# A graph, attention and expert layer on one core: two opening stages in one, and another order of gathers, adds and weight loads in the experts

**Trace summary.** The page is one execution under the profiler, slowest core; times in us unless marked ns, Lnnn a source line. Parts: engine busy times, 40 slices in busy tenths (PEclk is TensorE's granted clock), DMA queues, the critical chain, the costliest instruction groups (busy, mean ns, idle before and its releaser), DMA issues. The chain is left out here.

```text
span 6073.2 us, 86394 instructions
## 1 busy us (share of the span) xinstructions
PE 4404.4 (73%) x20831; PEld 3240.0 (53%) x20831; DVE 3263.1 (54%) x8933; ACT 2788.6 (46%) x8556; POOL 3514.6 (58%) x3659
## 2 busy tenths in 40 slices
PE   7288888888888888646666666666655256988997
PEld 4266666666666667534444444444444144656665
DVE  3377767777777777745454555554544463222222
ACT  2276666767666777334444444433333121222222
POOL 0377777777777775047777777777777201333332
PEclk9699988999989999768787877777777658999999
DMA  4688888888888886345555555556665333111111
GB/s 161 175 244 237 238 238 242 243 240 245 240 238 243 244 242 188 105 127 141 142 141 141 142 142 141 139 148 167 167 167 158 108 98 137 44 44 43 44 45 33
DMA packets 689328, 975.28 MB, mean 161 GB/s; under 512 B 390218, under 2 KB 482216, under 8 KB 688606
## 3 DMA queue, kind: packets, MB, share of 16 engines
q0 software_dynamic: 228304, 716.77, 41.3%
q1 hardware_dynamic: 459998, 252.19, 15.0%
q10 hardware_dynamic: 560, 1.05, 0.0%
HBM read 899.62 MB, written 64.56 MB: 159 GB/s over the span
## 5 line engine op out<-in xcount | busy, mean ns | idle before, releaser
L806 POOL DMA_INDIRECT walk_ring<-s_h,walk_index x3320 | 3195.7, 963 | 1354.7 <-issue 931.4
L967 PE MATMUL walk_pM<-walk_ring,walk_hit 128*128 128x262 f32 (+1 forms) x9960 | 2774.3, 432 | 12.3 <-ACT walk_ring L831 7.6
L967 PEld LDWEIGHTS walk_pM<-walk_ring,walk_hit 128*128 128x128 f32 x9960 | 2037.1, 212 | 417.5 <-issue 71.0
L831 ACT ACTIVATE walk_ring<-walk_ring 128x128 f32<-128x128 f32 (+1 forms) x6640 | 2134.3, 414 | 5.4
L1197 DVE TENSOR_TENSOR acc<-walk_pM,acc 128x520 f32 (+1 forms) x1494 | 833.3, 558 | 591.6 <-PE walk_pM L967 570.5
L821 ACT ACTIVATE walk_ring<-walk_gap 128x40 f32<-128x40 f32 (+1 forms) x249 | 54.1, 258 | 1907.8 <-DVE walk_gap L1159 1907.8
L871 PE MATMUL walk_pC<-all_ident,walk_best 128*84 128x128 f32 (+1 forms) x166 | 62.2, 375 | 1063.4 <-DVE walk_best L1115 965.5
L871 PEld LDWEIGHTS walk_pC<-all_ident,walk_best 128*84 128x84 f32 (+1 forms) x166 | 20.7, 125 | 1125.8 <-issue 1125.8
L1164 DVE TENSOR_TENSOR walk_hit<-walk_pK,walk_meta 128x512 f32<-128x512 f32 x830 | 560.8, 676 | 12.1 <-PE walk_pM L967 0.5
L1897 ACT ACTIVATE expert_hT<-expert_pG,expert_b 128x128 f32<-128x128 f32 x840 | 228.3, 382 | 724.4 <-PE expert_pG L1967 724.3
L1115 DVE TENSOR_TENSOR walk_best<-walk_ring,walk_dt 128x40 f32<-128x40 f32 (+1 forms) x249 | 47.1, 216 | 861.3 <-DMA walk_ring<-s_h,walk_index 861.3
(11 more groups left out here) (308 smaller groups left out, 4031.9 us busy)
## 6 DMA issues: line engine op xcount, KB each, us to landing
walk_hitT<-s_places SPq DMA_DIRECT2D x166, 640.0 KB, 6.6
walk_ring<-s_h,walk_index POOLq DMA_INDIRECT x3320
expert_w<-in_fw_dram SPq DMA_DIRECT2D x16, 1024.0 KB, 13.1
walk_goal<-walk_target SPq DMA_DIRECT2D x830, 6.0 KB
walk_goal<-walk_target SPq DMA_DIRECT2D x830, 1.5 KB
walk_xk<-s_xT SPq DMA_DIRECT2D x98, 128.0 KB, 2.7
walk_resets<-s_resets SPq DMA_DIRECT2D x415, 20.0 KB
s_h<-node_h_out SPq DMA_DIRECT2D x7, 1056.0 KB, 4.3
```

The lines of the kernel that those rows point to most:

```text
L806: pool.indirect_dma_start(ring[:, r % RS, t, :], None, table, bass.IndirectOffsetOnAxis(ap=index[:, r % TS, t:t + 1], axis=0)).then_inc(ro ...
L831: last = nc.scalar.activation(row, row, ACT.Copy, scale=ring[:, r % RS, t, at + FH:at + FH + 1])
L967: last = nc.tensor.matmul(pM[:, b, a, 0:WIDE], hit[:, (r * CGROUPS + g) % HBUF, t % GROUP, :], ring[:, r % RS, t, a * HALF_ROW:a * HALF_RO ...
```

**Old kernel.**

| what | value |
|---|---|
| profiled execution, its own time | 6074.89 us |
| its span | 6073.2 us |
| PE busy | 4404.4 us (73%) |
| POOL busy | 3514.6 us (58%) |
| DVE busy | 3263.1 us (54%) |
| ACT busy | 2788.6 us (46%) |
| mean granted TensorE clock | 0.846 of full speed |

**Computes.**

```python
xn = layernorm(x)                                   # 6250 nodes x 256
h = xn @ W1                                         # 4 heads x 128, the first graph layer
logits = leaky_relu((h.a_src)[src] + (h.a_dst)[dst])  # 200000 edges, sorted by dst
x = x + gat2(prelu(gat1(xn, src, dst))) + attention_mix(xn)
xf = layernorm(x)
top_w, top_i = top_k(xf @ Wg + bg, 2)               # 8 experts, two for each token
top_w = softmax(top_w)
for e in range(8):                                  # 256 -> 1024 -> 256
    y = gelu(xf @ W1[e] + b1[e]) @ W2[e] + b2[e]
    out += top_w_of(e) * y
return x + out
```

**Patch.**

`node_pass` and `edge_pass` become one stage, `first_pass`. The input's tiles are measured, and their inverse roots taken, in parts of ten tiles, the first part ahead of the loop and the others between its tiles. The steps of the edge tables are dealt out over the tiles of the loop on DVE, TensorE and the store queue; table transposes use two single PSUM buffers, one table at a time.

In `expert_pass` the token buffers go from four to six, so tokens are gathered five tiles ahead; DVE adds the totals of tile t - 1 before it copies the tokens of tile t + 2; the weights of expert 0 are loaded alone, those of expert 1 once two tiles of tokens are turned, and each further expert's when the one before has landed.

```diff
-def node_pass(nc, k, d):
+def first_pass(nc, k, d):
...
-def edge_pass(nc, k, d):
...
+        XP = 10
+        XPARTS = [(c, min(c + XP, NT)) for c in range(0, NT, XP)]
+        TABLES = [(j, n) for j in range(SJ) for n in range(3)]
+        T_ENDS, T_WALK, T_WINDOWS, T_PLACE, T_TURN = 1, 4, 8, 12, 22
...
+                def store_tables(i):
+                    if i == 2:
+                        sp.wait_ge(windows_ready, 1)
...
+                    if i == 4:
+                        sp.wait_ge(places_ready, 1)
...
+                    if i == 6:
+                        sp.wait_ge(table_copied, len(TABLES))
...
+                for i in range(TRIPS):
+                    store_tables(i)
+                    for s, (lo, hi) in enumerate(UPARTS):
+                        tiles = slice(i * U + lo, i * U + hi)
+                        sp.wait_ge(row_ready, i * U + hi)
...
+                def prepare_norm(t):
+                    if t == 0:
+                        measure(1, range(*XPARTS[1]))
+                    c = t // XP + 2
+                    if c < len(XPARTS) and t % XP >= XP // 2:
+                        lo, hi = XPARTS[c]
+                        first = lo + 2 * (t % XP - XP // 2)
+                        measure(c, range(first, min(first + 2, hi)))
+                    c = t // XP + 1
+                    if c < len(XPARTS) and t % XP == 0:
+                        variances(c)
+                    if c < len(XPARTS) and t % XP == 2:
+                        inverse_roots(c)
...
+                def edge_work(t):
+                    if t == T_ENDS:
+                        find_ends()
+                    if t == T_WALK:
+                        plan_walk()
+                    if t == T_WINDOWS:
+                        keep_windows()
+                    if T_PLACE <= t < T_PLACE + 8:
+                        edge_step(t - T_PLACE)
+                    if T_TURN <= t < T_TURN + len(TABLES):
+                        copy_table(t - T_TURN)
...
+                list_firsts()
+                measure(0, range(*XPARTS[0]))
+                variances(0)
+                find_rows()
+                attention_weights()
+                inverse_roots(0)
+                for t in range(U):
+                    norm(t)
+                for t in range(NT):
+                    dve.wait_ge(multiplied, t + 1)
+                    nc.vector.tensor_copy(k["attn1"][:, t, :], pA[:, t % 2, 0:2 * HEADS1]).then_inc(a_copied, 1)
+                    if t + U < NT:
+                        norm(t + U)
+                    prepare_norm(t)
+                    edge_work(t)
...
@@ -1806,7 +1859,7 @@
-    SX = 4
+    SX = 6
...
                 for e in range(NEXP):
+                    if e == 1:
+                        sp.wait_ge(x_turned, 2)
+                    if e >= 2:
+                        sp.wait_ge(weights_in[e - 1], 32)
+                        sp.sem_inc(experts_in, 1)
                     sp.dma_start(w1[:, e, :, :], d["fw1"][e].rearrange("(k p) h -> p k h", p=P)).then_inc(weights_in[e], 16)
                     sp.dma_start(w2[:, e, :, :], d["fw2"][e].rearrange("(c p) o -> p c o", p=P)).then_inc(weights_in[e], 16)
                     if e == 0:
                         sp.dma_start(b2[:, :, :], d["fb2"].partition_broadcast(P)).then_inc(bias_in, 16)
-                for e in range(NEXP):
-                    sp.wait_ge(weights_in[e], 32)
-                    sp.sem_inc(experts_in, 1)
+                        sp.wait_ge(weights_in[e], 32)
+                        sp.sem_inc(experts_in, 1)
+                sp.wait_ge(weights_in[NEXP - 1], 32)
+                sp.sem_inc(experts_in, 1)
...
                 for t in range(TT):
                     if t + 1 < TT:
                         copy_pre(t + 1)
+                    if t >= 1:
+                        add_total(t - 1, expert[t - 1])
                     if t + 2 < TT:
                         copy_tokens(t + 2)
-                    if t >= 1:
-                        add_total(t - 1, expert[t - 1])
                     expert[t] = take_out(t)
...
-        node_pass(nc, k, d)
-        edge_pass(nc, k, d)
+        first_pass(nc, k, d)
```

More of the change, by code:

```diff
@@ L146, in _ @@
             nc.gpsimd.tensor_copy(k["count"][:, :], count_i[:, :])
-def node_pass(nc, k, d):
+def first_pass(nc, k, d):
     with ExitStack() as ctx:
-        m = Memory(nc, ctx, "node")
+        m = Memory(nc, ctx, "first")
         x = m.sb("x", [P, NT, D])
@@ L180, in node_pass @@
[L180 to L300, removed]
-                for t in range(NT):
-                    b = t % 2
-                    if t + 1 < NT:
-                        if t >= 1:
-                            pe.wait_ge(turned_out, t)
-                        turn(t + 1)
-                    pe.wait_ge(turned_out, t + 1)
-                    if t >= 2:
-                        pe.wait_ge(h_copied, t - 1)
-                        pe.wait_ge(a_copied, t - 1)
-                    for kk in range(DK):
-                        nc.tensor.matmul(pH[:, b, :], xT[:, t % U, kk, :], w1[:, kk, :], start=(kk == 0), stop=(kk == 1))
-                    for kk in range(DK):
-                        last = nc.tensor.matmul(pA[:, b, 0:2 * HEADS1], xT[:, t % U, kk, :], wa[:, kk, :],
-                                                start=(kk == 0), stop=(kk == 1))
-                    last.then_inc(multiplied, 1)
@@ L319, in edge_pass @@
-def edge_pass(nc, k, d):
-    with ExitStack() as ctx:
-        m = Memory(nc, ctx, "edge")
         first_i = m.sb("first_i", [1, P], I32)
@@ L356, in edge_pass @@
         index = m.sb("index", [P, SP, TPS], I32)
+        pT = m.ps("pT", [P, 2, 512])
+        pH = m.ps("pH", [P, 2, F1])
+        pA = m.ps("pA", [P, 2, 512])
         pF = m.ps("pF", [P, 512])
-        pO = m.ps("pO", [P, 512])
-        pT = m.ps("pT", [P, 2, 3, 512])
+        pE = m.ps("pE", [P, 512])
+        E = TPS * P
+        firsts, ends, turned_w = pF[:, 0:P], pF[:, P:P + NW], pF[0:SJ, 2 * P:3 * P]
+        tables = [a[:, 0:TPS * P] for a in (pF, pE)]
+        XP = 10
+        XPARTS = [(c, min(c + XP, NT)) for c in range(0, NT, XP)]
+        TABLES = [(j, n) for j in range(SJ) for n in range(3)]
+        T_ENDS, T_WALK, T_WINDOWS, T_PLACE, T_TURN = 1, 4, 8, 12, 22
+        loaded = [m.sem(f"loaded{c}") for c in range(len(XPARTS))]
+        weights_in = m.sem("weights_in")
+        weights_ready = m.sem("weights_ready")
+        stats_done = m.sem("stats_done")
+        root_done = m.sem("root_done")
+        normed = m.sem("normed")
+        turned = m.sem("turned")
+        turned_out = m.sem("turned_out")
+        multiplied = m.sem("multiplied")
+        h_copied = m.sem("h_copied")
+        a_copied = m.sem("a_copied")
+        row_ready = m.sem("row_ready")
+        tails_cleared = m.sem("tails_cleared")
+        stored = [m.sem("stored0"), m.sem("stored1")]
         firsts_in = m.sem("firsts_in")
@@ L396, in _ @@
[L396 to L401 removed]
+                for (lo, hi), sem in zip(XPARTS, loaded):
+                    sp.dma_start(x[:, lo:hi, :], d["x"].rearrange("(t p) c -> p t c", p=P)[:, lo:hi, :]).then_inc(sem, 16)
@@ L402, in _ @@
+                for s in range(2):
+                    sp.wait_ge(stored[s], 32 * TRIPS)
                 sp.wait_ge(tables_out, 16 * 10)
@@ L418, in _, with root, copy_turned @@
                                             bass.IndirectOffsetOnAxis(ap=etile_i[:, j:j + 1], axis=0)).then_inc(edges_in, 16)
+            @block.scalar
+            def _(act):
+                act.dma_start(w1[:, :, :], d["w1"].rearrange("(k p) f -> p k f", p=P)).then_inc(weights_in, 16)
+                act.dma_start(avec[:, 0:HEADS1, :], d["a_src1"].partition_broadcast(P)).then_inc(weights_in, 16)
+                act.dma_start(avec[:, HEADS1:, :], d["a_dst1"].partition_broadcast(P)).then_inc(weights_in, 16)
+                def root(c):
+                    lo, hi = XPARTS[c]
+                    act.wait_ge(stats_done, c + 1)
+                    nc.scalar.activation(half[:, lo:hi], var[:, lo:hi], ACT.Sqrt, bias=eps[:, 0:1]).then_inc(root_done, 1)
+                def copy_turned(t):
+                    act.wait_ge(turned, t + 1)
+                    if t >= U:
+                        act.wait_ge(stored[part_of(t % U)], 32 * (t // U))
+                    nc.scalar.copy(xT[:, t % U, :, :].rearrange("p k n -> p (k n)"), pT[:, t % 2, 0:D]).then_inc(turned_out, 1)
+                root(0)
+                act.wait_ge(tails_cleared, 1)
+                copy_turned(0)
+                for t in range(NT):
+                    if t + 1 < NT:
+                        copy_turned(t + 1)
+                    act.wait_ge(multiplied, t + 1)
+                    if t >= U:
+                        act.wait_ge(stored[part_of(t % U)], 32 * (t // U))
+                    heads = by_head(h_out[:, t % U, :], 2, P)
```

(166 more changed lines are left out.)

132 lines of the change are left out of this document (38 added, 94 removed).

**Predicted.** The prediction took the experts to be bound by the larger of TensorE's 7.98 us and the loop of totals, set at 8.15 us a tile; savings of 100 + 17 + 55 = 172 us gave 5902 us, range 5862 to 5950.

**After the run.** New time over old: 0.9652, so faster.

The kernel after takes 5874.91 us (median of 5870.98 to 5876.56). Against the kernel before, timed beside it at 6084.08 us, the ratio is 0.9652 (95% interval 0.9622 to 0.9683): about 212 us, 3.5%, off. All times of this document are of the faster of two states in which the chip ran; one run of the kernel with the merged stage alone fell into the slower one (6140.12 us at a granted clock of 0.736) and is left out.

A forecast was written before the change was run, and what follows sets the result against it.

The forecast's parts named there:

- the experts' loop: Experts, first to last multiplication down: 104 periods go from 9.12 to 8.15 us, 100 us saved.
- a ring of tokens, scatter and totals: Experts: four token buffers tie two round trips together, giving 9.12 us a tile; five tiles ahead removes TensorE's wait.
- the lead of the gather: Experts: a tile's tokens are gathered only after an earlier tile's scatter has landed; part of the 9.12 us period.
- the copy in front of the add: Experts: DVE adds totals only behind the copy of gathered tokens; part of the 9.12 us period.
- the new limit: Experts after the change: larger of TensorE's 7.98 us and the loop of totals; taken as 8.15 us a tile.
- the loop of totals: Experts: add, scatter, landing, gather, landing; 7.76 us in the undisturbed tail, some 0.3 us more in the stage.
- The slower landing: Experts: the scatter's landing is slower on average in the stage than in the tail, adding some 0.3 us.
- The price of the spread weight loads: Experts' first tiles: the other experts' 14 MB arrive beside the gathers, giving back 10 us.
- The start of the experts: First multiplication up: starts some 27 us earlier with expert 0's weights loaded alone; net 17 us after giving back 10.
- The merged stage: Before the walk: start 13 us earlier, loop gains about 10 and some 8 us; walk starts near 180, 55 us saved.
- The tail: Experts, last multiplication down to the end: no change forecast, 0 us.
- The walks: Between the two changed stretches: the walks keep their time, 0 us change.

**Why the prediction was right in direction and mechanism, and some 27 us short.**

The prediction took 172 us off, to 5902 us; the kernel took 5874.91 us, and the profiles lie 198.4 us apart. The main cause of the outcome is the experts' loop, 108.9 of the 198.4 us: GpSimd issues the token gather behind its wait for a scatter's landing, so with three tiles of lead TensorE waited for tokens in nearly every tile (96.3 us in 99 waits, at 9.12 us a tile), and with five tiles of lead it doesn't, and the tiles follow at TensorE's own 7.98 us. With four token buffers put back alone the kernel took 5986.76 us instead of 5874.91 and TensorE waited 80.4 us for tokens; with four buffers and the old order, but the token gather moved ahead of the gather of totals, the median period was 7.98 us again.

- That a ring of tokens, scatter and totals set the period: right. The prediction named two links of it in one breath, the lead of the gather and the copy in front of the add. The second was no cause by itself: with the copy put back in front beside six buffers the kernel took 5881.10 us, the same within the measurement, and with the add in front beside four buffers the period was still 8.88 us.
- The step that failed in size is the new limit. The prediction took the larger of TensorE's 7.98 us a tile and the loop of totals (add, scatter, landing, gather, landing), which it read as 7.76 us off the last two adds of the kernel before, plus 0.3 for a slower landing of the scatter, and set 8.15. Measured: 7.98 us, with the add waiting for nothing. 104 x 0.17 is 17.7 us, most of the 19 by which this stretch was under-forecast. What the loop of totals takes alone can be read in the kernel with the copy in front of the add and six buffers: its adds have fallen behind beside the weight loads, so each waits for its totals, and from 5077 to 5120 us they follow one another at 6.95 to 7.41 us, faster than TensorE's tiles.

```profile
5091.08 0.48 DVE L1983 SCALAR_TENSOR_TENSOR expert_total<-expert_out,expert_xin,expert_total 128x256 f32<-128x256 f32 x1 [4.30 <-DMA expert_total<-out_dram,all_token_in]
...
5098.08 0.48 DVE L1983 SCALAR_TENSOR_TENSOR expert_total<-expert_out,expert_xin,expert_total 128x256 f32<-128x256 f32 x1 [4.35 <-DMA expert_total<-out_dram,all_token_in]
```

That is 1.32 us from add to scatter, 2.67 to the gather of totals and 3.01 until the add. The slower landing was right (2.7 us from a scatter to the gather in the middle, 2.4 in the tail), but the gather's totals are usable after 2.9 to 3.0 us here, and after 4.0 us in the tail of the kernel before. So the loop of totals lay about 1 us a tile under TensorE, and the tail was the wrong place to read it. Why a gather takes longer in the tail stays open.

- The price of the spread weight loads, forecast at 10 us: 12.5 us. With all weights loaded at once the stretch from the first multiplication down to the last took 827.37 us instead of 839.91, with the tiles 7.98 us apart from the first, and the start came 27.4 us later.
- The start of the experts, forecast 27 us earlier: 26.9 us.
- The merged stage, forecast 55 us: 56.7 us. Its two halves were each off a little. TensorE starts 12.9 us earlier (13 forecast). From there to the copy of the last tile's row it takes 141.6 us instead of 118.4, so 23 us more where 18 were forecast: 10 for the table transposes, and 8 for steps of DVE that outlast a tile. TensorE's busy time there grew by 10 us, but its waits came to 13.1 us, and 6.0 of them were one wait for a row store that stood behind the stores of the tables, which the prediction had put at nothing; no wait of TensorE in that loop names DVE. And the gap from that row to the walk's first load is 8.3 us instead of the 14 that were taken for it.
- The tail was forecast to stay: it is 3.9 us shorter, by an effect that no term of the prediction stands for: GpSimd's closing drain takes 2.17 us with six token buffers, where it took 8.95 with four, and the last add comes 3.0 us later. The walks were forecast to stay: 1.9 us shorter, well within the 13.6 us by which the same walks differ from kernel to kernel.

On why the place behind a landing costs so much, the Trainium skill, page "DMA: Bandwidth & Descriptors", section "Anatomy of one DMA — SWDGE (gpsimd) path", says that a transfer issued by GpSimd has about 2.0 us of fixed cost, most of it the wait until the target memory confirms the last byte, and that any wait on a semaphore is the issuing sequencer's. The trace agrees in kind: after the issue of a scatter GpSimd stands 1.70 us for its landing, and whatever is queued behind that wait stands with it. How much of the 1.70 us is the confirmation, no run here shows.

**What to carry to other kernels.**

In a queue that issues in order, a prefetch written behind a wait for a landing is no prefetch beyond its lead; write the transfers that depend on nothing ahead of the wait, or give them one more buffer, and check on the timeline which of the two the loop needed. When a loop is taken off the critical path, work out the next one before crediting the gain, and read it where it runs in the steady middle of the stage: here the last adds gave 7.76 us a tile for it, and the middle 7.0. Loading what is needed first ahead of the rest starts the stage earlier, but the rest then lands beside the loop and slows its short transfers; count both. And when a stage gets shorter, look at its last row too: here 6.8 us came off the drain behind it.

**What the runs showed of the hardware that had not been expected.**

In the merged stage two stores of very small pieces seem to hold up the large stores issued behind them in the same queue. The store queue issues the edge tables (1.8 MB in four stores, then two of 7 KB in pieces of two numbers, 8 bytes) from 112.25 to 122.65 us, and then the row stores at 122.69 and 123.52 us:

```profile
112.25 6.28 SPq L267 DMA_DIRECT2D s_resets<-first_reset  x4
118.57 4.08 SPq L270 DMA_DIRECT2D s_through<-first_through  x2
122.69 0.79 SPq L282 DMA_DIRECT2D s_h<-first_h_out  x1
123.52 0.51 SPq L283 DMA_DIRECT2D s_xT<-first_xT  x1
...
133.42 0.37 ACT L320 COPY first_xT<-first_pT 128x256 f32<-128x256 f32 x1 [7.94 <-DMA s_xT<-first_xT]
...
133.85 3.78 PE L553 MATMUL first_pH<-first_w,first_xT 128*128 128x512 f32 x4 [6.04 <-ACT first_xT L320]
```

The row stores land some 10 us after their issue; ScalarE waits 7.94 us for the buffer and TensorE 6.04 us behind it. From 122.6 to 128.6 us the DMA engines are 70% busy or more in each of ten slices, but move 25 to 99 GB/s in nine of them: 0.45 MB in all, with 1737 of the 1986 packets under 512 bytes. The packets of the row store that go between them (2112 bytes) take 416 ns each there, where they took 90 before. All seven kernels with the merged stage show a longest wait for this store of 7.7 to 8.1 us. The clock then adds to it. By stretch (window; us, busy us and instructions of PE, PEld, DVE, ACT and POOL; granted clock, DMA share, GB/s):

```profile
133.00:138.10 5.10, 4.25 (x8) 2.17 (x9) 0.00 (x0) 1.23 (x4) 0.00 (x0) 0.50 0.56 205
138.10:171.50 33.40, 32.68 (x143) 19.93 (x143) 7.26 (x29) 12.89 (x40) 0.00 (x0) 0.98 0.58 220
```

After the 6 us of idleness TensorE is granted 0.50 of its clock, the lower of its two levels (1.2 GHz of 2.4), and the multiplication takes 3.78 us where it takes 1.88 at the full clock. That the small stores are the cause is read from the trace and not shown; a kernel with the tables stored elsewhere wasn't tried.
